# The first half of wk loaded and cast in the normalisation block, through half-width staging buffers shared with the wf scan

## The edit

The normalisation block loads wf in 32 half-width slices of 128x1024 (512 KB) where it loaded 16 of full width (1 MB). On the same queue and through the same two staging buffers it then loads the 16 slices of the first half of wk, which ScalarE casts into the bf16 buffer of the matmul group. The staging buffers and that bf16 buffer are allocated ahead of the block and handed to the group, which starts with the second half of wk. The hook tail_sync is not used by any call.

```diff
@@ -215,6 +215,8 @@
                     hh = 2 * p + h
                     for ic in range(CH):
                         jj = hh * CH + ic
+                        if jj < preL:
+                            continue
                         if jj >= 2:
                             eng, sname, tgt = castrec[jj - 2]
                             e.wait_ge(sem[sname], tgt)
@@ -222,6 +224,8 @@
                                         s["wt"][ic * 128:(ic + 1) * 128,
                                                 (h * HC):(h + 1) * HC]),
                             "sw%d" % (jj % 2), 16)
+            if tail_sync is not None:
+                tail_sync(e)
 
         swtot = [b["sw0"], b["sw1"]]
         swtarget = [0] * (NH * CH)
@@ -257,7 +261,7 @@
 
         v_casts_at = {}
         s_casts_at = {}
-        for jj in range(NH * CH):
+        for jj in range(preL, NH * CH):
             r = release[jj // CH]
             (v_casts_at if castrec[jj][0] == "V" else s_casts_at
              ).setdefault(r, []).append(jj)
@@ -425,6 +429,13 @@
     es1 = contextlib.ExitStack()
     xn_sb = es1.enter_context(nc.sbuf_tensor("xn_sb", [128, CH, T_OWN], BF16))
 
+    es_pre = contextlib.ExitStack()
+    g1wbf0 = es_pre.enter_context(
+        nc.sbuf_tensor("g1wbf0", [128, CH, HC], BF16))
+    g1mwstg = [es_pre.enter_context(
+        nc.sbuf_tensor("g1mwstg%d" % i, [128, HC], F32)) for i in range(2)]
+    g1_pre_recs = []
+
     with contextlib.ExitStack() as es:
         ec = es.enter_context
         xh16 = ec(nc.sbuf_tensor("xh16", [128, CH, T_STG], F16))
@@ -521,19 +532,19 @@
             ecB = esB.enter_context
             pb1 = ecB(nc.psum_tensor("pb1", [128, 512], F32))
             pb2 = ecB(nc.psum_tensor("pb2", [128, 512], F32))
-            SCW = min(512, C)
+            SCW = min(512, HC)
             ps_sc = ecB(nc.psum_tensor("ps_sc", [1, SCW], F32))
             ps_bc = ecB(nc.psum_tensor("ps_bc", [128, 4], F32))
-            wstg = [ecB(nc.sbuf_tensor("fs_w%d" % i, [128, C], F32))
-                    for i in range(2)]
-            habs = [ecB(nc.sbuf_tensor("fs_a%d" % i, [128, C], F16))
+            habs = [ecB(nc.sbuf_tensor("fs_a%d" % i, [128, HC], F16))
                     for i in range(2)]
             sctile = ecB(nc.sbuf_tensor("sctile", [1, SCW], F32))
             sctiny = ecB(nc.sbuf_tensor("sctiny", [1, 4], F32))
             blk = esB.enter_context(nc.Block())
             b = snap()
-            QC = _tchunks(C)
+            QC = _tchunks(HC)
             nbc = len(TC_STG)
+            NSL = 2 * CH
+            NSLK = NSL + CH
 
             @blk.tensor
             def _(e):
@@ -544,13 +555,13 @@
                              start=True, stop=True)
                     inc(e.matmul(pb2[:, :t1 - t0], onesK1[:, :],
                                  stat2[:, t0:t1], start=True, stop=True), "smm")
-                for ic in range(CH):
-                    e.wait_ge(sem["scv"], b["scv"] + ic + 1)
+                for sl_ in range(NSL):
+                    e.wait_ge(sem["scv"], b["scv"] + sl_ + 1)
                     for j, (q0, q1) in enumerate(QC):
                         mm = e.matmul(ps_sc[:, :q1 - q0], ones16[:, :],
-                                      habs[ic % 2][:, q0:q1],
-                                      start=(ic == 0 and j == 0),
-                                      stop=(ic == CH - 1 and j == len(QC) - 1))
+                                      habs[sl_ % 2][:, q0:q1],
+                                      start=(sl_ == 0 and j == 0),
+                                      stop=(sl_ == NSL - 1 and j == len(QC) - 1))
                     inc(mm, "smm")
                 e.wait_ge(sem["srd"], b["srd"] + 1)
                 e.matmul(ps_bc[:, 0:1], onesK1[:, :], sctiny[:, 0:1],
@@ -562,12 +573,22 @@
 
             @blk.sync
             def _(e):
-                for ic in range(CH):
-                    if ic >= 2:
-                        e.wait_ge(sem["scv"], b["scv"] + ic - 1)
-                    inc(e.dma_start(wstg[ic % 2][:, :],
-                                    w_d["wf"][ic * 128:(ic + 1) * 128, :]),
-                        "sw%d" % (ic % 2), 16)
+                for sl_ in range(NSLK):
+                    if sl_ >= 2:
+                        if sl_ - 2 < NSL:
+                            e.wait_ge(sem["scv"], b["scv"] + sl_ - 1)
+                        else:
+                            e.wait_ge(sem["scs"],
+                                      b["scs"] + (sl_ - 2 - NSL) + 1)
+                    if sl_ < NSL:
+                        ic, h = sl_ // 2, sl_ % 2
+                        src = w_d["wf"][ic * 128:(ic + 1) * 128,
+                                        h * HC:(h + 1) * HC]
+                    else:
+                        ic = sl_ - NSL
+                        src = w_d["wk"][ic * 128:(ic + 1) * 128, 0:HC]
+                    inc(e.dma_start(g1mwstg[sl_ % 2][:, :], src),
+                        "sw%d" % (sl_ % 2), 16)
 
             @blk.scalar
             def _(e):
@@ -576,14 +597,22 @@
                     e.activation(rb_sb[:, t0:t1], pb1[:, :t1 - t0], AF.Copy)
                     inc(e.activation(m2b_sb[:, t0:t1], pb2[:, :t1 - t0],
                                      AF.Copy), "sev")
-                for ic in range(CH):
-                    swp = "sw%d" % (ic % 2)
-                    e.wait_ge(sem[swp], b[swp] + 16 * (ic // 2 + 1))
-                    if ic >= 2:
-                        e.wait_ge(sem["smm"], b["smm"] + nbc + ic - 1)
-                    inc(e.activation(habs[ic % 2][:, :], wstg[ic % 2][:, :],
-                                     AF.Abs), "scv")
-                e.wait_ge(sem["smm"], b["smm"] + nbc + CH + 1)
+                for sl_ in range(NSLK):
+                    swp = "sw%d" % (sl_ % 2)
+                    e.wait_ge(sem[swp], b[swp] + 16 * (sl_ // 2 + 1))
+                    if sl_ < NSL:
+                        if sl_ >= 2:
+                            e.wait_ge(sem["smm"], b["smm"] + nbc + sl_ - 1)
+                        inc(e.activation(habs[sl_ % 2][:, :],
+                                         g1mwstg[sl_ % 2][:, :], AF.Abs),
+                            "scv")
+                    else:
+                        ic = sl_ - NSL
+                        inc(e.activation(g1wbf0[:, ic, :],
+                                         g1mwstg[sl_ % 2][:, :], AF.Copy),
+                            "scs")
+                        g1_pre_recs.append(("S", "scs", cnt["scs"]))
+                e.wait_ge(sem["smm"], b["smm"] + nbc + NSL + 1)
                 e.activation(scale_sb[:, :], ps_bc[:, 0:1], AF.Copy)
                 e.activation(thr_sb[:, :], ps_bc[:, 1:2], AF.Copy)
                 e.activation(nthr_sb[:, :], ps_bc[:, 2:3], AF.Copy)
@@ -622,7 +651,7 @@
                                            OP.add)
                     inc(e.tensor_copy(xn_stg[s][:, :], xnf[:, 1 + LANE:T_STG]),
                         "sv")
-                e.wait_ge(sem["smm"], b["smm"] + nbc + CH)
+                e.wait_ge(sem["smm"], b["smm"] + nbc + NSL)
                 e.tensor_copy(sctile[:, :], ps_sc[:, :])
                 e.drain()
                 e.reduce_sum(sctiny[:, 3:4], sctile[:, :], axis=AX.X)
@@ -651,10 +680,21 @@
                 e.wait_ge(sem["st1"], cnt["st1"])
 
     with contextlib.ExitStack() as es:
-        mov_kv = es.enter_context(
-            nc.sbuf_tensor("mov_kv", [128, CH, T_ALL], BF16))
-        sh = make_shared(es, "g1", T_ALL, want_quant=True, want_row=True,
-                         want_sig=False, want_g2=True)
+        ec = es.enter_context
+        mov_kv = ec(nc.sbuf_tensor("mov_kv", [128, CH, T_ALL], BF16))
+        sh = {"es": es,
+              "wbf": [g1wbf0,
+                      ec(nc.sbuf_tensor("g1wbf1", [128, CH, HC], BF16))],
+              "mwstg": g1mwstg,
+              "mwm2": [ec(nc.sbuf_tensor("g1mwm2%d" % i, [128, HC], F32))
+                       for i in range(2)],
+              "rowst": [ec(nc.sbuf_tensor("g1row%d" % i, [128, T_ALL], F32))
+                        for i in range(2)],
+              "sigst": None,
+              "g2st": [ec(nc.sbuf_tensor("g1g2s%d" % i, [128, 512], BF16))
+                       for i in range(2)],
+              "ps": [ec(nc.psum_tensor("g1ps%d" % i, [128, 512], F32))
+                     for i in range(8)]}
         mm_group([
             spec(w_d["wk"], TC_ALL, "exp_row", mov_kv, mov_load=sxk,
                  store_ap=sek),
@@ -662,7 +702,8 @@
                  store_ap=svd),
             spec(w_d["wf"], TC_OWN, "silu_g2", xn_sb, quant=True,
                  bias_vec=vec_sb["bfv"], store_ap=sg2),
-        ], sh)
+        ], sh, pre=dict(preL=CH, recs=g1_pre_recs))
+    es_pre.close()
     es1.close()
 
     es_o = contextlib.ExitStack()
```

## The program it belongs to

```python
x = L0_attn_x                                  # (2, 4096, 2048)
xn = layernorm(x)
prev = concat([xn[:, 1:2], xn[:, :-1]], axis=1);  xx = prev - xn
xk, xv, xr, xg = (xn + xx * tm for tm in (tm_k, tm_v, tm_r, tm_g))
r, k, v = xr @ Wr.T, xk @ Wk.T, xv @ Wv.T
g = sigmoid(xg @ Wg.T)
wkv = wkv_scan(k, v, exp(-exp(time_decay)), time_first)
o = sigmoid(r) * wkv * g @ Wo.T
s = layernorm(o) * ln_g + ln_b
scale = mean(abs(Wf))
w_t = clip(round(Wf / (scale + 1e-10)), -1, 1) * scale
return x + s * silu(xn @ w_t.T + bias)
```

## The kernel as it stood

| | us |
|---|---|
| median of 3 runs | 1601.48 (1598.28 to 1601.89) |
| the profiled execution | 1606.04 |
| its span, slowest core (core 3) | 1604.5 |
| spans of the 8 cores | 1582.0 to 1604.5 |
| PE busy | 821.1 (51%) |
| PE weight load busy | 363.9 (23%) |
| VectorE busy | 600.8 (37%) |
| ScalarE busy | 461.6 (29%) |
| GpSimd busy | 117.5 (7%) |

### Profiler output for the unedited kernel

One profiled execution on the slowest core, in us unless ns is written; L12 is line 12 of the kernel. 1 busy time (PEld: TensorE's weight loads), 2 busy tenths in 40 slices (PEclk: granted clock), 3 DMA queues, 4 the chain that ended last, 5 costly groups with the idle time before them and its releaser, 6 DMA issues. The chain is left out here.

```text
span 1604.5 us, 12076 instructions; the slowest of 8 cores (1582.0 to 1604.5 us)
## 1 busy us (share of the span) xinstructions
PE 821.1 (51%) x3834; PEld 363.9 (23%) x3834; DVE 600.8 (37%) x977; ACT 461.6 (29%) x604; POOL 117.5 (7%) x190
## 2 busy tenths in 40 slices
PE   3443100034949389989920947708674207996300
PEld 0110000012524145543400423303231103432000
DVE  0158897011010002665006354447633620000497
ACT  4533100112212121121212434433344421436321
POOL 0011122000000000011100000000000020000010
PEclk8555555567979699999965978858887658999655
DMA  3368433766263753764156354455444462420187
GB/s 120 118 222 295 177 137 137 213 181 189 87 191 130 233 173 113 203 179 132 37 163 178 105 158 131 134 169 153 146 137 146 112 172 64 121 76 0 50 252 222
DMA packets 86911, 238.92 MB, mean 149 GB/s; under 512 B 11584, under 2 KB 15680, under 8 KB 84800
## 3 DMA queue, kind: packets, MB, share of 16 engines
q1 hardware_dynamic: 52128, 139.57, 31.4%
q0 software_dynamic: 20896, 76.56, 13.7%
q10 hardware_dynamic: 13824, 22.03, 4.3%
HBM read 180.44 MB, written 53.48 MB: 146 GB/s over the span
## 5 line engine op out<-in xcount | busy, mean ns | idle before, releaser
L966 PE MATMUL rgo_ps<-mov_rg,rgo_wbf 128*128 128x512 bf16 x1024 | 235.5, 394 | 209.6 <-ACT rgo_wbf L783 69.5
L389 PE MATMUL g1ps<-mov_kv,g1wbf 128*128 128x512 bf16 (+1 forms) x1536 | 258.0, 333 | 154.4 <-ACT g1wbf L255 72.9
L783 ACT ACTIVATE rgo_wbf<-rgo_mw 128x512 bf16<-128x512 f32 x192 | 119.6, 630 | 310.6 <-DMA rgo_mw<-wr 108.2
L389 PEld LDWEIGHTS g1ps<-mov_kv,g1wbf 128*128 128x128 bf16 x1536 | 132.2, 100 | 280.1 <-issue 162.9
L966 PEld LDWEIGHTS rgo_ps<-mov_rg,rgo_wbf 128*128 128x128 bf16 x1024 | 102.6, 101 | 342.5 <-issue 231.4
L966 PE MATMUL rgo_ps<-wkv_sb,rgo_wbf 128*128 128x512 bf16 x512 | 117.6, 395 | 85.1 <-DVE wkv_sb L892 77.9
L253 DVE CAST g1wbf<-g1mwstg 128x1024 bf16<-128x1024 f32 x32 | 22.2, 694 | 282.0 <-DMA g1mwstg<-wk 106.2
L389 PE MATMUL g1ps<-xn_sb,g1wbf 128*128 128x512 bf16 x512 | 114.2, 387 | 8.5 <-DVE g1wbf L250 8.5
L317 ACT ACTIVATE g1row<-g1ps 128x512 f32<-128x512 f32 (+1 forms) x96 | 44.5, 492 | 145.6 <-PE g1ps L389 129.2
L966 PEld LDWEIGHTS rgo_ps<-wkv_sb,rgo_wbf 128*128 128x128 bf16 x512 | 51.5, 101 | 151.1 <-issue 95.2
L255 ACT ACTIVATE g1wbf<-g1mwstg 128x1024 bf16<-128x1024 f32 x32 | 33.8, 1056 | 163.7 <-DMA g1mwstg<-wk 77.7
(11 more groups left out here) (119 smaller groups left out, 877.6 us busy)
## 6 DMA issues: line engine op xcount, KB each, us to landing
fs_w<-wf SPq DMA_DIRECT2D x16, 1024.0 KB, 7.9
g1mwstg<-wk SPq DMA_DIRECT2D x32, 512.0 KB, 5.0
g1mwstg<-wv SPq DMA_DIRECT2D x32, 512.0 KB, 5.0
g1mwstg<-wf SPq DMA_DIRECT2D x32, 512.0 KB, 5.2
rgo_mw<-wr SPq DMA_DIRECT2D x64, 256.0 KB, 3.4
rgo_mw<-wg SPq DMA_DIRECT2D x64, 256.0 KB, 3.3
rgo_mw<-wo SPq DMA_DIRECT2D x64, 256.0 KB, 3.2
xstg<-x SPq DMA_DIRECT2D x16, 576.5 KB, 4.3
```

The costliest lines, as they stand in the source:

```text
L389: mm = e.matmul(bank[:, :t1 - t0], wbf[hh % 2][:, ic, oc * 128:(oc + 1) * 128], s["mov"][:, ic, t0:t1], start=(ic == 0), stop=(ic == CH - 1))
L783: e.activation(wbf[ss % 2][:, ic, :], mwstg[jj % 2][:, :], AF.Copy).then_inc(sem["scs"], 1)
L966: mm = e.matmul(bank[:, :t1 - t0], wbf[ss % 2][:, ic, oc * 128:(oc + 1) * 128], phs[p]["mov"][:, ic, t0:t1], start=(ic == 0), stop=(ic == ...
```

## Expected

Two waits were taken to set the time: VectorE in the normalisation block, and the last wk cast ahead of ScalarE's first eviction. 47 us saved less 10 for stalls and 2 for clock gave 35 us less: 1566 us, range 1550 to 1584.

## On the chip

Change in run time: -2.6%.

| | before | after |
|---|---|---|
| median of 10 runs each, us | 1603.26 | 1563.42 |
| ratio, 95% interval | | 0.974 (0.971 to 0.9771) |
| profiled span, slowest core | 1604.5 (core 3) | 1557.6 (core 4) |
| mean of the eight cores' spans | 1595.6 | 1548.2 |
| PE starts in the first matmul group | 348.1 | 315.4 |

The kernel is 2.6% faster, some 42 us by the ratio (37 to 46). Two of the ten executions of each kernel fell in a slower state of the chip, and the ratio leaves them out. The two profiled executions lie 47 us apart (1606.04 and 1559.12 us), so traces of this pair show some 5 us more than the typical gain. Single cores differ by several us as well, so means over the eight cores are given where a reading hangs on a few us. The page of after: span, busy times, and the group of PE that the change aims at (busy, mean ns, idle before it and what ended most of that).

What follows compares the result with a forecast made beforehand.

Steps and rivals of the forecast that it cites:

- The last cast moves 47 us earlier.: First matmul group: with 16 of 32 wk slices taken out, the last cast moves from 394.2 to about 347, 47 us.
- PE's eight early groups fit ahead of it and hide nothing more.: First matmul group: PE's eight bank-filling groups fit ahead of the last wk cast and hide no more time; no separate size.
- The contention lasts longer and costs VectorE 10 to 14 us.: Normalisation block: contention lasts some 75 us longer, seven more tiles, three more 4.6 us store stalls, 10 to 14 us.
- 48 slices at 3.2 us end near 250, inside VectorE's 274.: Normalisation block: 48 half slices at 3.2 us each, from about 96, end near 250, before VectorE ends at 274.
- The block ends with VectorE.: Normalisation block: VectorE ends it; PE waits 99.7 us for it, until 273.8, leaving ScalarE, load queue and TensorE room.
- The 2 us for TensorE's clock: Allowance in the sum: a TensorE clock that gives back some of the gain, 2 us.
- The way to a slower kernel: Normalisation block: half slices at 5.6 us end near 365, block grows 88 us against 47 saved, 1642 us; slower: chance 0.04.

## Looking back

### Why the prediction was right

The forecast was 1566 us with 1550 to 1584; measured were 1563.42 us and a ratio of 0.974 (0.971 to 0.9771), about 42 us less.

**The main cause.** ScalarE had all its wk casts of both halves ahead of its first eviction in its program, and TensorE has eight banks. So TensorE could do eight groups, and the time of everything behind was set by the last of the wk casts, however early TensorE started. The change loads and casts 16 of the 32 slices in the block ahead, the normalisation, where the transfers had room (DMA share 37% between 180 and 280 us, 85% with the change). What shows it is the kernel before with one edit, the second half's casts given to VectorE: no load moved, the stall was gone, and the ratio was 0.9832 (0.9773 to 0.989), 27 us. The last cast moved from 394.2 to 349.3 us, TensorE's second start from 395.9 to 351.0, and the mean span of the cores by 47 us. The Trainium skill, page "PSUM — Partial Sum Buffer", section "Engine vs sequencer instructions", says that ScalarE's queue is strictly first in, first out. The trace agrees: in the kernel before TensorE was through its eight banks at 372.3, and the first eviction came at 395.2, right behind the last cast.

With that edit in both kernels, the one before and the changed one, TensorE ran its first matmuls without the stall in both, and the preload was worth 1.7% (ratios 0.9832 and 0.9668), 27 us in place of 42. It was then TensorE's first start that counted, 28 us earlier in the mean of eight cores. So what the preload is worth, and through which start, depends on the order of casts and evictions.

- *The last cast moves 47 us earlier.* Right, but for the later start of the group: it moved by 44.9 us. Counted from the group's first load it came 109.5 us later before (394.2 less 284.7) and 61.9 us later after (349.3 less 287.4), 47.6 us less for 16 slices, 3.0 us a slice. The distance that was forecast, the one that the first half had needed before, was 62.2 us. With only 8 slices preloaded the distance was 82.4 us and the ratio 0.9859 (0.9817 to 0.9901), between the two ends.
- *"PE's eight early groups fit ahead of it and hide nothing more."* Right for casts in this order. With 8 slices preloaded TensorE's first start was 9.1 us later than with 16 (318.0 for 308.9 in the mean of eight cores), its second 24.0 us later, and the time 1.2% longer in ratio, some 19 us. The first start alone doesn't account for that.
- *The contention lasts longer and costs VectorE 10 to 14 us.* This term was wrong, and wrong in its step: the stall of 4.6 us on every second tile, seen beside slices of 1 MB, was carried over to the longer stretch of half slices as if it hung on the traffic alone. VectorE's stalls for its stores came to 12.0 us (10 of them) where they had been 13.7 (3 of them), and in the mean of eight cores to 8.7 for 9.1. The half-width scan alone brought that mean down to 6.0, and its ratio was 0.9968 (0.9939 to 0.9998), so half-width slices eased the stores and the wk loads took most of that back. With a full-width scan and the preload the mean was 15.1: there the mechanism shows, at 6 us more than before.
- *48 slices at 3.2 us end near 250, inside VectorE's 274.* Wrong in size. (Two buffers with a landing of 5.0 us and a pass of 1.1 give 3.05 us a slice, near the 3.2 that was used.) The 5.0 us landing it used belongs to the first matmul group, a stretch without the normalisation's stores. Beside them slices landed in 6.7 and 6.9 us, the pace was 4.0 us a slice (95.8 to 283.0 us for 48), and the last cast came at 283.0 us, 11.6 us after VectorE's end at 271.5. Even so it did not end the block on this core.
- *"The block ends with VectorE."* It ends with the landing of VectorE's last store. The group started 6.9 us after that landing on all eight cores of the kernel before and on seven of the changed one; on the eighth, where the last cast ended 0.4 us ahead of the group, it was 7.1. The store took 3.5 us before, when the loads were long over, and 8.5 us beside the last wk loads. VectorE's end came 2.3 us earlier, the store landed 5.0 us later after its issue, and the group started 2.7 us later: the block's real cost, in place of the 10. In the mean of eight cores it was 2.1 us.
- *The 2 us for TensorE's clock* were not seen: the landmark at the start of wv moved 43.8 us, the second start 44.9, a difference of 1.1 us on one pair of cores and of 0.2 in the mean of eight. The granted clock of the stretch from 280 to 480 us was 0.81 for 0.72, that from 480 to 700 us 0.92 for 0.90.

So the sum was 47.6 less 2.7, 44.9 us on the profiled cores, where 35 were forecast; 42 by the timed ratio. The saving was foreseen to a microsecond on these cores, and by its mechanism. The cost of the block was not: it came out small because finer slices eased the stores and because the preload's last cast, 33 us later than forecast, still ended ahead of the next group. That part of the forecast was luck.

The way to a slower kernel, 1642 us with each half slice at the pace of a whole one, had the right direction, since a half slice did take more than half as long. Its price was too high: 5.6 us a slice counts the whole scan from its first load at 82.6, while ScalarE's passes over whole slices, from 95.7 to 170.2 in the kernel before, came every 5.0 us. By these, 48 slices from 96 would end near 334, a block 57 us longer and a kernel of about 1611 us. The pace measured was 4.0.

The landing times of the normalisation block, of loads and of stores (issues by tile, KB each, median us to landing), in the kernel before and in the one after:

```profile
fs_w<-wf SPq DMA_DIRECT2D x16, 1024.0 KB, 7.9
...
xn_sb<-xn_stg POOLq DMA_DIRECT2D x16, 256.0 KB, 3.6
```

```profile
g1mwstg<-wf SPq DMA_DIRECT2D x32, 512.0 KB, 6.7
g1mwstg<-wk SPq DMA_DIRECT2D x16, 512.0 KB, 6.9
...
xn_sb<-xn_stg POOLq DMA_DIRECT2D x16, 256.0 KB, 8.4
```

Half the bytes land in 6.7 us where the whole took 7.9 (5.8 to 6.9 over the eight cores, and 7.9 to 8.6), and the stores of xn, 3.6 us in the median of before where more than half of them ran without loads beside them, take 8.4.

The Trainium skill, page "DMA: Bandwidth & Descriptors", section "Bandwidth", advises transfers of 1 MiB and more for at least 75% of peak. The direction agrees here: the scan of the same 16.8 MB ended at 217.7 us in halves (271.5 less the wait of 53.8) and at 174.1 whole (273.8 less 99.7). How much of that is the transfer and how much the round trip over two buffers, no run here separates.

**What stays open.** Whether moving the second half's casts to VectorE makes the changed kernel faster is open by its times: the ratio of that kernel was 0.9668 with an interval from 0.959 to 0.9745, and the changed kernel's is 0.974 (0.971 to 0.9771). In its trace the 10.7 us stall is gone. Whether half-width slices are worth anything once the preload is there is open too: with a full-width scan the ratio was 0.9708 (0.9632 to 0.9783), though TensorE's second start came 7 us later in the mean of eight cores. And why stalls of VectorE get smaller with half-width slices, by shorter packets or by a steadier flow, wasn't tried.

### What to carry to other kernels

When an engine's program has work for later ahead of the step that frees a buffer for TensorE, the time is set by the end of that work and not by TensorE's start; look for a start, a run of exactly as many groups as there are banks, and a second wait. A prologue load moved into a stage that another engine bounds can be worth its full length in the stretch that it leaves, here 47.6 us, as long as the new chain ends inside the stage. Price that chain with landing times taken beside the stage's own traffic, and price the stage's last store with loads beside it: here it took 8.5 us for 3.5, and that was the stage's cost. The same gate can also be loosened by giving the later work to another engine, which here took 27 us off the kernel before without moving a load.

### What the runs showed of the hardware

- Halving a load from 1 MB to 512 KB shortened its landing, beside the stores of the normalisation, from 7.9 to 6.7 us on the profiled cores (medians of 7.9 to 8.6 and of 5.8 to 6.9 over the eight). In the first matmul group of the kernel before, without those stores, 512 KB landed in 5.0 us.
- Stores of 256 KB beside wf loads of 1 MB took up to 11.9 us to land, beside loads of 512 KB up to 9.7 us (the half-width scan alone) and up to 10.1 us with the preload too. With no loads beside them they took 3.5 us.
- The first matmul group started 6.9 us after the landing of the block's last store, in the kernel before and in the changed one (on one core of the latter 7.1).
- In the changed kernel one core had a mean granted clock of 0.842 and a span of 1547.5 us, and a core of the same die at 0.760 took 1544.5 us. In seven executions of that kernel the eleven cores at 0.842 to 0.849 had spans 1.4 us longer in the mean than the other cores of the same execution, so the clock didn't show in their time. In eleven executions of the kernel before, nineteen such cores were 3.8 us shorter, 0.2% of the span.
